# Slot rows of a graph network: norms applied a turn later, and batch norm sums by squares and reductions in place of a gram matmul

## The diff under test

- The slots' sums for batch norm no longer come from a gram matmul. ScalarE writes `relu(share * product)` into units of eight tiles, one instruction for each tile (the share is positive, or zero for dead rows); every four pairs it squares the unit; VectorE adds up unit and square over their tiles. The fold adds up the 25 partial sums of each kind and turns them with two matmuls against a column of ones.
- `rows` multiplies by `share` in place of `share2`, since the unit carries one factor already.
- In the first pass a norm is applied two turns behind its centring instead of one, the look-ahead is 7 turns instead of 5, its small buffers are 8 instead of 4, and the first group sizes are 2, 2, 4 instead of 4, 4.
- `slots.g` is cleared by ScalarE at the end of the second hypergraph convolution, no longer by GpSimd during counting (where a table of that stage now borrows its space).
- The last stage passes a stored chunk on three turns behind instead of four.

```diff
                 if stage == 1:
+                    rows = net.nothing[:, 0:1].broadcast_to([P, CT * AW])
+                    nc.scalar.activation(tables.slots.g[:, :, :].rearrange("p t f -> p (t f)"), rows, ACT.Copy)
                     tables.roots(act)
...
-        self.gram_mask = sb("gram_mask", [P, 2, 2 * GW])
+        self.sums = sb("sums", [P, 2, OCTETS, F])
+        self.one = sb("one", [P, 1])
...
-        nc.gpsimd.memset(slots.g[:, :, :], 0.0)
...
-    step(nc.vector.tensor_tensor(work["gram"][:, :, :], slots.gram[:, 0:2 * GW].rearrange("p (o n) -> p o n", o=1).broadcast_to([P, 2, 2 * GW]),
-                                 slots.gram_mask[:, :, :], ALU.mult))
-    step(nc.vector.tensor_reduce(moments[:, :], work["gram"][:, :, :], AX.X, ALU.add))
-    step(nc.vector.tensor_tensor(moments[:, :], moments[:, :], mv[:, :], ALU.add))
+    for n in range(2):
+        nc.vector.tensor_reduce(work["total"][:, n, :], slots.sums[:, n, :, :].rearrange("p o f -> p f o"), AX.X, ALU.add
+                                ).then_inc(m.fold_out.sem, 1)
+    step(nc.vector.tensor_copy(moments[:, :], mv[:, :]))
+    dve.wait_ge(m.fold_in.sem, m.fold_in.at(1))
+    step(nc.vector.tensor_tensor(moments[0:F, :], mv[0:F, :], work["slot_sums"], ALU.add))
     nc.vector.tensor_scalar(moments[:, :], moments[:, :], 2.0 / N, None, ALU.mult).then_inc(m.fold_out.sem, 1)
-    dve.wait_ge(m.fold_in.sem, m.fold_in.at(1))
+    dve.wait_ge(m.fold_in.sem, m.fold_in.at(2))
...
     if layer:
-        pe.wait_ge(m.fold_out.sem, m.fold_out.at(1))
+        pe.wait_ge(m.fold_out.sem, m.fold_out.at(2))
+        for k in range(2):
+            last = nc.tensor.matmul(work["slot_sums"][:, k:k + 1], work["total"][:, k, :], slots.one[:, :], start=True, stop=True)
+        last.then_inc(m.fold_in.sem, 1)
+        pe.wait_ge(m.fold_out.sem, m.fold_out.at(3))
         nc.tensor.matmul(mixed, net.pair_mean[:, :], work["moments"][:, :], start=True, stop=True).then_inc(m.fold_in.sem, 1)
-        n = 1
+        n = 3
...
-GRAMS = 4
-
-
-NORM_LAG = 5
-NORM_SIZES = [4, 4] + [8] * 23
+UNITS = 3
+
+
+NORM_LAG = 7
+NORM_RING = 8
+NORM_SIZES = [2, 2, 4] + [8] * 23
...
         if late:
-            for n in self.starting(p - 1):
+            for n in self.starting(p - 2):
                 apply(n)
...
-        r = [sb(f"r{k}", [P, 2, F]) for k in range(GRAMS)]
+        unit = [sb(f"unit{k}", [P, 8, F]) for k in range(UNITS)]
+        square = [sb(f"square{k}", [P, 8, F]) for k in range(2)]
...
+        def unit_tiles(p):
+            return unit[p // 4 % UNITS][:, 2 * (p % 4):2 * (p % 4) + 2, :]
+
+        def octet(o):
+            return slice(0, min(8, CT - 8 * o))
...
                 def rows(p):
                     dve.wait_ge(m.r_ready.sem, m.r_ready.at(p + 1))
                     pair = slice(2 * p, 2 * p + 2)
-                    nc.vector.tensor_tensor(slots.g[:, pair, 0:F], r[p % GRAMS][:, :, :], over(slots.share2[:, pair], 2, F),
+                    nc.vector.tensor_tensor(slots.g[:, pair, 0:F], unit_tiles(p), over(slots.share[:, pair], 2, F),
                                             ALU.mult).then_inc(m.g_ready.sem, 1)
+                    if p % 4 == 3 or p == PAIRS:
+                        sums_of(0, p // 4, unit[p // 4 % UNITS])
+                    if p % 4 == 1 and p > 4:
+                        squares(p // 4 - 1)
+
+                def sums_of(n, o, values):
+                    nc.vector.tensor_reduce(slots.sums[:, n, o, :], values[:, octet(o), :].rearrange("p t f -> p f t"), AX.X, ALU.add
+                                            ).then_inc(m.summed.sem, 1)
+
+                def squares(o):
+                    dve.wait_ge(m.sq_done.sem, m.sq_done.at(o + 1))
+                    sums_of(1, o, square[o % 2])
...
                 rows(PAIRS)
+                squares(OCTETS - 1)
...
                 def relus(p):
                     act.wait_ge(m.product_done.sem, m.product_done.at(p + 1))
-                    if p >= GRAMS:
-                        act.wait_ge(m.gram_done.sem, m.gram_done.at(p - GRAMS + 1))
-                    nc.scalar.activation(r[p % GRAMS][:, :, :], prod[p % 2][:, 0:2 * F].rearrange("p (t f) -> p t f", t=2), ACT.Relu
-                                         ).then_inc(m.r_ready.sem, 1)
+                    if p % 4 == 0 and p // 4 >= UNITS:
+                        act.wait_ge(m.summed.sem, m.summed.at(2 * (p // 4 - UNITS) + 1))
+                    for j in range(2):
+                        last = nc.scalar.activation(unit_tiles(p)[:, j, :], prod[p % 2][:, j * F:(j + 1) * F], ACT.Relu,
+                                                    scale=slots.share[:, 2 * p + j:2 * p + j + 1])
+                    last.then_inc(m.r_ready.sem, 1)
                     if p < PAIRS and not last_layer:
                         nc.scalar.activation(slots.s[:, 2 * p:2 * p + 2, 0:F], prod[p % 2][:, 2 * F:4 * F].rearrange("p (t f) -> p t f", t=2),
                                              ACT.Relu).then_inc(m.s_ready.sem, 1)
+
+                def square_units(o):
+                    act.wait_ge(m.r_ready.sem, m.r_ready.at(min(4 * o + 4, units)))
+                    if o >= 2:
+                        act.wait_ge(m.summed.sem, m.summed.at(2 * (o - 1)))
+                    nc.scalar.activation(square[o % 2][:, octet(o), :], unit[o % UNITS][:, octet(o), :], ACT.Square).then_inc(m.sq_done.sem, 1)
...
                         relus(p - 1)
+                    if p % 4 == 1 and p > 4:
+                        square_units(p // 4 - 1)
                 take(PAIRS)
                 relus(PAIRS)
+                square_units(OCTETS - 1)
...
-                def gram(p):
-                    pe.wait_ge(m.g_ready.sem, m.g_ready.at(p + 1))
-                    nc.tensor.matmul(slots.gram[:, 0:2 * GW], r[p % GRAMS][:, :, :].rearrange("p t f -> p (t f)"),
-                                     slots.g[:, 2 * p:2 * p + 2, 0:GW], start=p == 0, stop=p == PAIRS).then_inc(m.gram_done.sem, 1)
...
-                    if 3 <= p:
-                        gram(p - 3)
...
-                for c in range(NC + 4):
+                for c in range(NC + 3):
                     if 2 <= c < NC + 2:
                         store(c - 2)
-                    if 4 <= c:
-                        pass_chunk(c - 4)
+                    if 3 <= c:
+                        pass_chunk(c - 3)
                     if c < NC:
                         load(c)
```

More of the change, by code:

```diff
@@ L39 @@
 CT = TILES + FIX_TILES
+OCTETS = -(-CT // 8)
 HALF_T = TILES // 2
@@ L353, in count_nodes @@
         rows_counted, rows_before, start_ready = sem("rows_counted"), sem("rows_before"), sem("start_ready")
-        pairs = sb("pairs", [P, COLS, 2])
+        pairs = tables.slots.g[:, :, :].rearrange("p t f -> p (t f)")[:, 0:2 * COLS].rearrange("p (n o) -> p n o", o=2)
         names = ("dst", "src", "light")
@@ L965, in __init__ @@
         self.z_in, self.z_out = counts("m_z_in", Z_SLOTS), counts("m_z_out", Z_SLOTS)
-        self.hot_ready, self.sum_done, self.turn_ready, self.part_ready, self.product_done, self.r_ready, self.s_ready, self.g_ready, self.gram_done = (
-            count(n) for n in ("m_hot_ready", "m_sum_done", "m_turn_ready", "m_part_ready", "m_product_done", "m_r_ready", "m_s_ready", "m_g_ready", "m_gram_done"))
+        self.hot_ready, self.sum_done, self.turn_ready, self.part_ready, self.product_done, self.r_ready, self.s_ready, self.g_ready, self.sq_done, self.summed = (
+            count(n) for n in ("m_hot_ready", "m_sum_done", "m_turn_ready", "m_part_ready", "m_product_done", "m_r_ready", "m_s_ready", "m_g_ready", "m_sq_done", "m_summed"))
         self.rows_out, self.unit_done, self.z_ready, self.counted = (count(n) for n in ("m_rows_out", "m_unit_done", "m_z_ready", "m_counted"))
@@ L1005, in __init__ @@
         self.pick = sb("pick", [1, 2, AW])
-        self.gram = ctx.enter_context(nc.psum_tensor("slot_gram", [P, 512], F32))
         self.moments = sb("moments", [P, 2, 2 * NC])
@@ L1063, in constants @@
         nc.gpsimd.memset(slots.pick[:, :, :], 0.0)
-        nc.gpsimd.memset(slots.gram_mask[:, :, :], 0.0).then_inc(m.slots_step.sem, 1)
+        nc.gpsimd.memset(slots.one[:, :], 1.0).then_inc(m.slots_step.sem, 1)
         pool.wait_ge(m.slots_step.sem, m.slots_step.at(1))
         step = Chain(pool, m.slots_step.sem, m.slots_step.at(1))
[L1067 to L1072, removed]
         step(nc.gpsimd.memset(slots.pick[:, 0, F + 1:AW], 1.0))
@@ L1243, in past @@
         m = self.m
-        for count, n in ((m.edges_in, 112), (m.rows_ready, 8), (m.turned, 10), (m.keys_out, 32), (m.keys_in, 32), (m.slots_step, 7),
+        for count, n in ((m.edges_in, 112), (m.rows_ready, 8), (m.turned, 10), (m.keys_out, 32), (m.keys_in, 32), (m.slots_step, 3),
                          (m.root_in, 2), (m.root_out, 1)):
@@ L1565, in fold_vector @@
         dve.sem_inc(m.fold_out.sem, 1)
-        dve.wait_ge(m.fold_in.sem, m.fold_in.at(2))
```

(28 more changed lines are left out.)

## The program it belongs to

```python
h = relu(layernorm(x)); x = x + hypergraph_block(h, edge_index)
h = relu(layernorm(x)); x = x + gcn_block(edge_index, h)

def gcn_conv(x, src, dst, dinv, W, b):
    h = x @ W
    norm = (dinv[src] * dinv[dst])[:, None]
    agg = segment_sum(h[src] * norm, dst, num_segments=N)
    return agg + (dinv * dinv)[:, None] * h + b

def bn(x, gamma, beta):
    mean, var = jnp.mean(x, axis=0), jnp.var(x, axis=0)
    return gamma * (x - mean) * jax.lax.rsqrt(var + EPS) + beta

for W, b, gamma, beta in layers:        # three
    x = bn(relu(gcn_conv(x, src, dst, dinv, W, b)), gamma, beta)
```

## Baseline

| | before |
|---|---|
| time, median of 3 executions | 2134.66 us (2127.3 to 2135.53) |
| profiled execution, its own time | 2119.84 us |
| profiled execution, its span | 2118.1 us |
| busy PE / DVE / ACT / POOL | 1434.7 / 1226.7 / 915.8 / 1141.0 us |

### Its profile

One profiled execution on the slowest core, in us unless ns is written; L12 is line 12 of the kernel. 1 busy time (PEld: TensorE's weight loads), 2 busy tenths in 40 slices (PEclk: granted clock), 3 DMA queues, 4 the chain that ended last, 5 costly groups with the idle time before them and its releaser, 6 DMA issues. The chain is left out here.

```text
span 2118.1 us, 27602 instructions
## 1 busy us (share of the span) xinstructions
PE 1434.7 (68%) x7560; PEld 1000.0 (47%) x7560; DVE 1226.7 (58%) x2797; ACT 915.8 (43%) x2323; POOL 1141.0 (54%) x1100
## 2 busy tenths in 40 slices
PE   1887201027888882788888899999799999333331
PEld 0444101023444441676767677777577777222220
DVE  5877633327999993676677344444455554554441
ACT  1999000003888884344444244444334443222220
POOL 4000033533788786777730477771077775277675
PEclk9999655555888886899899899999899999555555
DMA  6993112116888874433320377777456665799993
GB/s 160 331 408 145 23 19 22 19 19 188 268 262 267 271 249 149 104 49 47 47 36 21 98 191 186 185 189 182 142 176 218 209 206 167 271 330 336 328 322 119
DMA packets 191785, 368.37 MB, mean 174 GB/s; under 512 B 101854, under 2 KB 116069, under 8 KB 188071
## 3 DMA queue, kind: packets, MB, share of 16 engines
q1 hardware_dynamic: 134708, 333.40, 48.1%
q0 software_dynamic: 36768, 23.08, 7.3%
q10 hardware_dynamic: 20179, 10.35, 1.8%
HBM read 191.61 MB, written 212.40 MB: 191 GB/s over the span
## 5 line engine op out<-in xcount | busy, mean ns | idle before, releaser
L1805 POOL DMA_INDIRECT slot_s<-slot_rows,slot_from_i x392 | 396.2, 1011 | 304.1 <-POOLq L1792 185.2
L1304 POOL DMA_INDIRECT slot_g<-node_floats,slot_node_i x198 | 250.7, 1266 | 97.4 <-issue 64.0
L1956 PE MATMUL p_sums<-p_hot,slot_s 128*66 128x256 f32 x784 | 248.5, 400 | 65.9 <-DVE p_hot L1848 63.8
L2181 POOL DMA_INDIRECT out<-slot_g,slot_node_i x198 | 197.7, 998 | 125.1 <-SPq L2098 66.3
L1957 PE MATMUL p_sums<-ident,slot_g 128*66 128x128 f32 x1176 | 232.7, 281 | 0.0
L1801 POOL DMA_INDIRECT slot_s<-node_floats,slot_src_i x196 | 191.9, 979 | 68.7 <-issue 59.4
L1860 DVE TENSOR_TENSOR slot_g<-p_r,slot_share 128x128 f32<-128x128 f32 x297 | 86.6, 292 | 230.3 <-ACT p_r L1913 230.2
L2135 PE MATMUL fr_ps<-ident,slot_s 128*128 128x128 f32 x392 | 96.2, 428 | 173.4 <-ACT slot_s L2123 173.4
L1905 ACT ACTIVATE p_turn<-p_sums 66x512 f32<-66x512 f32 x196 | 116.4, 594 | 203.4 <-PE p_sums L1957 203.4
L1957 PEld LDWEIGHTS p_sums<-ident,slot_g 128*66 128x66 f32 x1176 | 162.7, 143 | 67.5 <-issue 10.9
L1967 PEld LDWEIGHTS p_prod<-slot_slot_w,p_turn 66*128 66x128 f32 x1188 | 171.5, 200 | 48.4 <-issue 45.9
(11 more groups left out here) (436 smaller groups left out, 3136.6 us busy)
## 6 DMA issues: line engine op xcount, KB each, us to landing
p_z<-z_units SPq DMA_DIRECT2D x98, 512.0 KB, 4.6
z_units<-p_z SPq DMA_DIRECT2D x98, 512.0 KB, 3.1
node_floats<-zero SPq DMA_DIRECT2D x21, 1232.0 KB, 31.9
node_floats<-slot_s SPq DMA_DIRECT2D x49, 528.0 KB, 4.9
slot_s<-node_floats SPq DMA_DIRECT2D x49, 528.0 KB, 6.8
slot_s<-x_rows SPq DMA_DIRECT2D x49, 512.0 KB
z_units<-ds_z SPq DMA_DIRECT2D x49, 512.0 KB
slot_s<-z_units SPq DMA_DIRECT2D x49, 512.0 KB, 5.3
```

Source lines behind the costliest of these rows:

```text
L1304: pool.indirect_dma_start(out=slots.g[:, n, :], out_offset=None, in_=net.rows[:, :], in_offset=bass.IndirectOffsetOnAxis(ap=slots.node_i[: ...
L1805: pool.indirect_dma_start(out=slots.s[:, t, 0:GW], out_offset=None, in_=table[:, :], in_offset=bass.IndirectOffsetOnAxis(ap=slots.from_i[: ...
L1956: nc.tensor.matmul(view[:, j, :, :], slots.s[:, 2 * p + j, :], hot[p % HOTS][:, j, :, :], start=True, stop=False)
L2181: pool.indirect_dma_start(out=out[:, :], out_offset=bass.IndirectOffsetOnAxis(ap=slots.node_i[:, n:n + 1], axis=0), in_=slots.g[:, n, 0:F] ...
```

## Expected

Bounds: VectorE in the first pass, TensorE in the second, GpSimd's gathers in the third. Terms -40 (second), -35 (first), -7 (third) and +9 (folds) sum to -73, giving 2062 us, range 2028 to 2096.

## On the chip

Faster: a run takes 3.6% less time than it did.

| | before | after |
|---|---|---|
| time, median of 4 executions each | 2130.98 us | 2054.99 us (2047.9 to 2056.18) |
| ratio | 1 | 0.9637, 95% interval 0.9602 to 0.9672 |
| profiled execution's span | 2118.1 us | 2046.1 us |
| busy PE / DVE / ACT / POOL | 1434.7 / 1226.7 / 915.8 / 1141.0 us | 1340.1 / 1356.0 / 1024.0 / 1144.5 us |

The account below looks back on a forecast made before the run.

Parts of the forecast that it names:

- First pass, forecast -35 us: First message pass: VectorE paces it; applying a norm one turn later removes 74.9 us of root waits, net -35 us.
- 10 of lead: Start of the first pass: the first pair needs 16 gathered tiles ahead instead of 8, costing about 10 us.
- the 34 us given back: First pass, VectorE: 49 added reductions of 512 elements at 0.69 us each give back 34 us.
- Second pass, forecast -40 us for the gram product: Second pass, TensorE busy without a gap: dropping gram saves 98 x 0.45 = 44 us, taken as -40.
- 0.45 us per unit: TensorE's price of one gram unit: 134.5 us of matmul over 297 units.
- 1.4 and 1.25 us per pair: Second pass: ScalarE's and VectorE's busy time per pair; with the added work neither comes near 2.9 us.
- Third pass, forecast -7 us: Third pass: 44 us of gram mostly hidden behind GpSimd's gathers, leaving a saving of 7 us.
- its fold +3: Serial fold ending the third pass: two 1,600-element reductions, a matmul hop and last square replace two 260-column reads, +3 us.
- the floor that the gathers set: Third pass: 196 gathers with an issue gap of 0.3 us each hold it at about 250 us.
- The other two folds, forecast +3 us each: Serial folds ending the other passes: the same replacement of column reads by reductions, hop and square, +3 us each.
- The memset, forecast 0: Counting stage: GpSimd's 11 us memset lies beside longer-running counting, and ScalarE's clear falls in idle time, so 0.
- The last stage, forecast 0: Last stage moves data, DMA share 0.82; passing a chunk on one turn earlier is worth about 0.

## Afterwards

### Why the prediction was right, and where its steps were not

The forecast was 2062 us, 73 us less than before, and the kernel took 2055 (median), 76 less. **The main cause of the gain is the schedule of the norm in the first pass.** Before, VectorE reduced the variances, needed their roots from ScalarE in the same turn, and waited 74.9 us for them. With a norm applied two turns behind its centring, the roots are there. That schedule alone made the kernel before 52 us faster (2127.2 to 2075.6 us) and its first pass 55 us shorter (325 to 270 us). With only the deeper look-ahead and the norm still applied one turn behind, the time stayed (2127.9 and 2128.7 us) and the wait too (72.8 us). The whole change with the old schedule put back took 2112 us, 15 less than before. The forecast named that wait and that pass, which is why it had the right side. (The deeper look-ahead's own share, with the norm applied two turns behind, was not measured.)

The sum came out by terms that missed in both directions:

- **First pass, forecast -35 us** (75 of waits gone, 34 of reductions and 10 of lead given back, a little for the tail). Measured -56.7 us and +7.2 us for the longer lead, -49.5 together. The step that failed is the 34 us given back: it charged the reductions in full to a pass whose wait was gone. With the new schedule alone the pass took 269.9 us, and VectorE, busy for 208.0 us of it, waited 40.9 us for gathered rows. With the reductions added (48 of them in the pass, 49 us, so dearer than the 34 forecast) it took 268.5 us, with 1.4 us of those waits: they went into idle time. The forecast also left out TensorE's granted clock, which rose from 0.91 to 0.98. Before, 9 of 21 groups of four turns ran at a lower mean clock and took 14.1 to 14.6 us, the others, at full clock, 12.4 to 12.7; after, 20 of 21 ran at full clock, all but two of these in 10.8 or 10.9 us, and with the schedule alone all 21, in 10.5 to 12.1 us. Worked out from these, an estimate, the clock is some 17 of the 55 us that the schedule brought in the pass, and the wait itself the rest.
- **Second pass, forecast -40 us for the gram product.** Measured -24.9 us. The mis-sized term is 0.45 us per unit (the gram product of a pair), busy time divided by units. In the trace before, a gram unit starts at 1302.12 us with a length of 0.44 us, and the next matmul starts at 1302.40: the record overlaps the next one, and the turn of TensorE grows by 0.28 us there, and by 0.25 on the mean of 98 pairs. With the product left out and nothing in its place the second pass took 294.7 us, as long as after the change; the added squares and reductions cost nothing there, as forecast. (The forecast put ScalarE and VectorE at 1.4 and 1.25 us per pair by dividing 300 us of the pass by 98 pairs; by the whole pass it is 1.5 and 1.3 us, still far under the turn.)
- **Third pass, forecast -7 us, and its fold +3.** Measured +0.5 us together. From the first gather to the last sum it took 261.3 us before and 261.4 after. The failed step was to let a part of the lighter TensorE through the floor that the gathers set: with the gram product merely left out the third pass took 249.7 us instead of 250.0. Gathers are issued while the fold still runs, so the longer fold is hidden behind them too.
- **The other two folds, forecast +3 us each.** Measured +8.5 and +7.1 us. The mis-sized term is the reductions, and the clock was left out. The two of 1,600 elements took 5.6 us in each fold, where the masking and summing of 260 columns had taken 0.9: 4.7 us more. In the first gap another 2.8 us lie at the fix: its eight matmuls took 3.68 us instead of 1.94, at a granted clock of 0.5 instead of 1.0, as they also do with the gram product merely left out. The rest, 1.0 us in the first gap and 2.4 in the last, was not divided; the added matmul hop and the last square lie in it. The reductions read elements 64 apart: with neighbours read instead each took 1.81 us and not 2.82, and a reduction of 512 took 0.68 and not 1.03. By the Trainium skill, page "SBUF — State Buffer", section "Door 1: The DMA port swizzle", an engine that reads SBUF pays at each access that enters another line of 16 bytes; the durations agree with that in direction, at about half as much again; only these two steps were measured, so where the cost sets in is not shown.
- **The memset, forecast 0.** Measured -11.3 us, and -12.9 us in the kernel before with the clear alone moved to ScalarE (2127.2 to 2114.4 us). The failed step was to judge GpSimd's 11 us by where counting ends. VectorE's preparation of counting, on which everything there waits, ran at the same moment, and one of its instructions lasted 12.07 us beside the memset and 0.90 without. By the Trainium skill, page "SBUF — State Buffer", section "Who interferes with whom", VectorE in one of its two-port modes and GpSimd take turns on a pair of ports, and the one that comes second stands still until the other's instruction ends. The trace agrees in the main: VectorE's instruction ended 0.7 us after the memset, behind the short GpSimd instructions that followed it. Its record starts 0.4 us before the memset's, beside GpSimd's short instructions, so that it came second is not seen in the records, and in which mode it ran no run shows.
- **The last stage, forecast 0.** Measured -2.3 us, within what single executions of the kernel before differ (2125.9 to 2135.5 us). Passing a chunk on one turn earlier was not tried alone.

The errors nearly cancel: 14 us too little for the first pass and 11 for the memset, against 15 too much for gram and 14 for folds and third pass. The nearness of the total is partly luck. The parts also do not add up one by one. The sums by squares and reductions lengthened the first pass from 324.1 to 337.4 us with the old schedule (both with the clear on ScalarE), and left it with the new one (269.9 and 268.5 us). With the old schedule four turns at full clock grew from about 12.5 to 13.0 us, and the waits for roots shrank from 74.9 to 55.5 us: the reductions took the place of a part of those waits only. The last seven turns were slower by the clock besides (24.5 us at 0.72, where the kernel before took 19.1 at 1.00). In totals that is 2 us of gain for this part with the old schedule (2114.4 to 2112.0 us) and about 8 with the new one (2075.6 to 2055.0, less the 13 of the clear), but each single ratio is uncertain by 5 to 7 us, so the totals alone do not part the two.

### What to carry to other kernels

When two engines hand a small result back and forth within a turn, first put a turn between question and answer; here that was worth 52 us and all other parts together 15 without it. Take the price of a matmul group from start to start in a steady turn, not from busy time divided by count. Where TensorE has gaps, compare its granted clock before and after: work taken off it may save nothing (here 12 us were lost), and where a wait goes and the clock rises with it, the two gains come together (here about 38 and 17 us, an estimate). Before an instruction of GpSimd is called hidden, look at the length of VectorE's instructions beside it, and compare a reduction with one of the same step between elements.

### What the runs showed of the hardware that was not expected

- A VectorE instruction on 128x196 int32 lasted 12.07 us while GpSimd ran a memset of 10.98 us, and 0.90 and 1.15 us in two kernels with only GpSimd's short instructions beside it. Its second call took 0.26 us in all three.
- The same reduction of 128x512 to 128x64 took 1029 ns with elements 64 apart and 677 ns with neighbours; 128x1600 to 128x64 took 2819 and 1814 ns.
- Less work made a pass slower: with TensorE's gram product left out, the first pass took 337 us instead of 325, at a granted clock of 0.89 instead of 0.91. Four turns at full clock took 12.4 to 12.7 us in both; 15 of 21 groups ran at a lower clock instead of 9, and took 13.9 to 14.6 us in either kernel. In the second pass, without a gap on TensorE in both, the clock was 0.99 and the same omission saved 25 us.
- The 196 gathers of the first pass took 249 to 256 us in six of the eight kernels run, with a median of 944 or 945 ns for one, and 261 and 265 us in the kernel after and in the one with the new schedule alone, with 1028 and 1012 ns. A third kernel with the new schedule, the one whose reductions read neighbours, took 250 us; what makes the difference stays open.
